# A causal convolution split between TensorE and VectorE, a shorter last doubling, and a sparse expert layer in one stream of tiles

**Trace summary.** One profiled execution on the slowest core, in us unless ns is written; L12 is line 12 of the kernel. 1 busy time (PEld: TensorE's weight loads), 2 busy tenths in 40 slices (PEclk: granted clock), 3 DMA queues, 4 the chain that ended last, 5 costly groups with the idle time before them and its releaser, 6 DMA issues. The chain is left out here.

```text
span 5217.2 us, 105214 instructions
## 1 busy us (share of the span) xinstructions
PE 4335.3 (83%) x41600; PEld 3396.4 (65%) x41676; DVE 3160.3 (61%) x5361; ACT 2315.9 (44%) x4075; POOL 1096.7 (21%) x813
## 2 busy tenths in 40 slices
PE   6999999999986337999977999998697999994167
PEld 4676767676753225888845788886485888884055
DVE  4777777777735664444343667765465667666833
ACT  2454545454523112444332666664334666662033
POOL 1334344444314420000030011100321011100022
PEclk9999999999987667999988999999798999997578
DMA  2111111111100003433100111110011111112075
GB/s 65 39 44 39 45 38 46 38 45 39 47 19 16 4 12 93 112 111 110 45 28 26 42 39 38 38 40 19 11 45 41 38 39 39 38 38 97 2 285 173
DMA packets 223148, 276.87 MB, mean 53 GB/s; under 512 B 34148, under 2 KB 192619, under 8 KB 221804
## 3 DMA queue, kind: packets, MB, share of 16 engines
q1 hardware_dynamic: 215820, 251.65, 16.3%
q0 software_dynamic: 6880, 18.85, 1.7%
HBM read 250.86 MB, written 29.88 MB: 54 GB/s over the span
## 5 line engine op out<-in xcount | busy, mean ns | idle before, releaser
L534 POOL TENSOR_TENSOR b_e_sum<-b_e_sum,b_e 128x1024 f32<-128x1024 f32 (+1 forms) x176 | 422.4, 2400 | 738.6 <-ACT b_e L740 738.6
L1247 DVE TENSOR_REDUCE b_max_parts<-b_maxima 128x4 f32<-128x1024 f32 (+1 forms) x448 | 497.7, 1111 | 112.0 <-PE b_maxima L1089 101.8
L839 DVE TENSOR_TENSOR b_eL<-b_e,b_eH 128x1024 fp32r<-128x1024 f32 (+1 forms) x208 | 446.0, 2144 | 120.5 <-ACT b_eH L743 119.1
L1216 ACT ACTIVATE b_e<-b_scores 128x1024 f32<-128x1024 f32 (+1 forms) x416 | 405.1, 1021 | 149.5 <-PE b_scores L1110 149.5
L740 ACT ACTIVATE b_e<-b_pair 128x1024 f32<-128x1024 f32 (+1 forms) x208 | 212.9, 1024 | 434.0 <-PE b_pair L603 434.0
L1259 DVE TENSOR_TENSOR b_e_of_both<-b_e 128x1024 f32<-128x1024 f32 x192 | 235.2, 1225 | 279.9 <-ACT b_e L1216 279.9
L792 DVE TENSOR_REDUCE b_max_parts<-b_pair 128x1 f32<-128x1024 f32 (+1 forms) x256 | 252.1, 987 | 209.9 <-PE b_pair L577 209.9
L603 PE MATMUL b_pair<-b_qH,b_kHX 128*128 128x512 f32 (+1 forms) x832 | 346.2, 416 | 5.0 <-DVE b_qS L807 2.6
L1062 PE MATMUL b_kv<-b_cX,b_w_hi 128*128 128x256 f32 (+1 forms) x896 | 260.4, 302 | 94.5 <-ACT b_values L1202 72.2
L1106 PE MATMUL b_scores<-b_q_of_pair,b_keys 32*128 32x128 f32 x6656 | 315.2, 301 | 8.8 <-ACT b_e L1216 7.5
L180 PE MATMUL b_proj<-w_out,feat_T 128*128 128x256 f32 (+1 forms) x528 | 144.2, 421 | 189.3 <-PEq L87 189.3
(11 more groups left out here) (542 smaller groups left out, 11724.1 us busy)
## 6 DMA issues: line engine op xcount, KB each, us to landing
b_raw<-in_ctx_tiles_dram SPq DMA_DIRECT2D x192, 256.0 KB, 2.8
b_raw<-in_ctx_tiles_dram SPq DMA_DIRECT2D x208, 224.0 KB, 2.5
b_w<-in_l_experts_dram SPq DMA_DIRECT2D x64, 384.0 KB, 10.8
b_ctx_for_stats<-in_ctok_dram SPq DMA_DIRECT2D x96, 193.0 KB, 2.5
b_ctx_tok<-in_ctok_dram SPq DMA_DIRECT2D x96, 192.0 KB, 2.7
b_xT<-in_ctxT_dram SPq DMA_DIRECT2D x48, 256.0 KB
slots_x<-zero_rows SPq DMA_DIRECT2D x94, 128.0 KB, 1.8
b_x_in<-slots_x SPq DMA_DIRECT2D x94, 128.0 KB, 2.9
```

Of the source, the lines that this page charges most:

```text
L534: nc.gpsimd.tensor_tensor(es[0:KT[n], u, :], es[0:KT[n], u, :], e[0:KT[n], s, :], ALU.add).then_inc(es_added, 1)
L839: nc.vector.tensor_tensor(eL[r, s, :], e[r, s, :], eH[r, s, :].bitcast(F32), ALU.subtract).then_inc(eL_ready, 1)
L1216: nc.scalar.activation(e[0:n, s, o, :].rearrange("p (c r n) -> p r c n", c=KD, r=PAIRS), Q[0:n, :, o, :, :], ACT.Exp).then_inc(exp_done, 1)
L1247: nc.vector.tensor_reduce(mx[:, half * 4:half * 4 + 4, (v + ahead) % VISITS], M[:, :, :].rearrange("p x (y n) -> p (x y) n", y=2)[:, :, 0: ...
```

**Timings so far.**

| what | us |
|---|---|
| median of 3 runs (lowest, highest) | 5233.93 (5224.27, 5236.92) |
| profiled execution, its own time | 5219.0 |
| its span | 5217.2 |
| VectorE ends the convolution kernel K | 4829.8 |
| ScalarE begins the convolution block | 4830.3 |
| ScalarE waits for the last shift | 101.5 |
| last weight transfer of the second expert group issued | 5096.3 |
| one weight transfer (384 KB), issue to landing, median | 10.8 |
| last matmul of the sparse layer ends | 5184.4 |

**Task.**

```python
def s4d_kernel(log_dt, log_A_real, A_imag, C_real, C_imag, length):
    dt = jnp.exp(log_dt)[:, None]
    A = -jnp.exp(log_A_real) + 1j * A_imag
    dtA = A * dt
    C = (C_real + 1j * C_imag) * (jnp.exp(dtA) - 1.0) / A
    t = jnp.arange(length, dtype=jnp.float32)
    vand = jnp.exp(dtA[:, :, None] * t)
    return 2.0 * jnp.einsum('dn,dnl->dl', C, vand).real
...
# causal convolution over the 64 positions, per channel d:
#   y[b, n, d] = sum over s <= n of K[d, s] * x[b, n - s, d]
# then Gelu, and a projection W with bias b, added to x
...
out0 = _moe_group(x2, router_w0, wg0, wu0, wd0, TOP_K)   # 32 experts, 2 chosen per token
out1 = _moe_group(x2, router_w1, wg1, wu1, wd1, TOP_K)   # another 32 experts
out = (out0 * TOP_K + out1 * TOP_K) / (TOP_K + TOP_K)
```

**Modification.** The last doubling computes only the real part. The convolution of chunk 1 becomes, for each shift, a matmul with a diagonal matrix that ScalarE makes from the identity and K, accumulated in PSUM, with x laid out by time; chunk 0 stays on VectorE, with two accumulators that alternate and are added at the end, and each shift touches only the positions that it reaches. The sparse layer runs the 94 tiles of both groups through its stages as one stream, with six y buffers for four and four spare weight buffers for three.

```diff
--- before.py
+++ after.py
@@ -2314,15 +2314,17 @@
                 spare = (v[F], w[F], th[F], em1[F])
                 product(Vr[:, :, 0, :], Vi[:, :, 0, :], cre[F], cim[F], qr[F], qi[F], spare)
                 n = 1
-                while n < SEQ:
+                while 2 * n < SEQ:
                     yr, yi = (x[:, :, :].unsqueeze(2).to_broadcast([P, KD, n, N2]) for x in (zr, zi))
                     product(Vr[:, :, n:2 * n, :], Vi[:, :, n:2 * n, :], Vr[:, :, 0:n, :], Vi[:, :, 0:n, :], yr, yi,
                             [x[:, :, 0:n, :] for x in temps])
                     n *= 2
-                    if n < SEQ:
-
-                        product(u[F], qr[F], zr[F], zi[F], zr[F], zi[F], spare)
-                        together(nc.vector.tensor_copy(zr[F], u[F]), nc.vector.tensor_copy(zi[F], qr[F]))
+                    product(u[F], qr[F], zr[F], zi[F], zr[F], zi[F], spare)
+                    together(nc.vector.tensor_copy(zr[F], u[F]), nc.vector.tensor_copy(zi[F], qr[F]))
+                yr, yi = (x[:, :, :].unsqueeze(2).to_broadcast([P, KD, n, N2]) for x in (zr, zi))
+                together(nc.vector.tensor_tensor(temps[0][:, :, :, :], Vr[:, :, 0:n, :], yr, ALU.mult),
+                         nc.vector.tensor_tensor(temps[1][:, :, :, :], Vi[:, :, 0:n, :], yi, ALU.mult))
+                together(nc.vector.tensor_tensor(Vr[:, :, n:SEQ, :], temps[0][:, :, :, :], temps[1][:, :, :, :], ALU.subtract))
                 chain.step(nc.vector.tensor_reduce(kern[:, :, :], Vr[:, :, :, :], AX.X, ALU.add))
                 ts(kern[:, :, :], kern[:, :, :], 2.0, None, ALU.mult, ALU.bypass)
 
@@ -2333,10 +2335,15 @@
 def causal_convolution_block(nc, m, t, kern):
 
     ctx, sb, ps, sem = scope(nc, m)
+    DIAGS = 4
     with ctx:
-        xpad = sb("xpad", [P, KD, BATCH, 2 * SEQ])
-        y = sb("y", [P, KD, TOK])
-        loaded, padded, zeroed, summed, copied = (sem(x) for x in ("loaded", "padded", "zeroed", "summed", "copied"))
+        y = sb("y", [P, 2, TOK])
+        xs = sb("x_by_time", [P, SEQ, BATCH])
+        diag = sb("diagonals", [P, DIAGS, P])
+        y_ps = ps("y_ps", [P, SEQ, BATCH])
+        loaded, cleared = sem("loaded"), sem("cleared")
+        summed, joined = [sem(f"summed{k}") for k in range(2)], sem("joined")
+        by_time, diag_ready, multiplied = sem("by_time"), sem("diag_ready"), sem("multiplied")
         with engines_block(nc, m) as block:
 
             @block.sync
@@ -2347,35 +2354,51 @@
 
             @block.gpsimd
             def _(pool):
-                for c in range(KD):
-                    nc.gpsimd.memset(xpad[:, c, :, 0:SEQ], 0.0).then_inc(padded, 1)
-                nc.gpsimd.memset(y[:, :, :], 0.0).then_inc(zeroed, 1)
+                nc.gpsimd.memset(y[:, 1, :].rearrange("p (b n) -> p b n", b=BATCH)[:, :, 0:1], 0.0).then_inc(cleared, 1)
+
+            @block.tensor
+            def _(pe):
+                pe.wait_ge(by_time, 1)
+                half = SEQ // 2
+                for s in range(SEQ):
+                    pe.wait_ge(diag_ready, s + 1)
+                    for first in (0, half):
+                        a = max(first, s)
+                        if a >= first + half:
+                            continue
+                        last = nc.tensor.matmul(y_ps[:, a:first + half, :].rearrange("p n b -> p (n b)"), diag[:, s % DIAGS, :],
+                                                xs[:, a - s:first + half - s, :].rearrange("p n b -> p (n b)"),
+                                                start=(s == 0), stop=(s == first + half - 1))
+                    last.then_inc(multiplied, 1)
 
             @block.scalar
             def _(act):
-                for c in range(KD):
-                    nc.scalar.copy(xpad[:, c, :, SEQ:2 * SEQ], m.xnT[:, c, :].rearrange("p (b n) -> p b n", b=BATCH)).then_inc(copied, 1)
-                for c in range(KD):
-                    act.wait_ge(summed, KD * SEQ + 2)
-                    nc.scalar.activation(m.featT[:, c, :], y[:, c, :], ACT.Gelu)
+                nc.scalar.copy(xs[:, :, :], m.xnT[:, 1, :].rearrange("p (b n) -> p n b", b=BATCH)).then_inc(by_time, 1)
+                for s in range(SEQ):
+                    if s >= DIAGS:
+                        act.wait_ge(multiplied, s - DIAGS + 1)
+                    nc.scalar.activation(diag[:, s % DIAGS, :], m.ident[:, :], ACT.Copy, scale=kern[:, 1, s:s + 1]).then_inc(diag_ready, 1)
+                act.wait_ge(multiplied, SEQ)
+                nc.scalar.activation(m.featT[:, 1, :].rearrange("p (b n) -> p n b", b=BATCH), y_ps[:, :, :], ACT.Gelu)
+                act.wait_ge(joined, 1)
+                nc.scalar.activation(m.featT[:, 0, :], y[:, 0, :], ACT.Gelu)
 
             @block.vector
             def _(dve):
-                dve.sem_inc(summed, 2)
-                dve.wait_ge(copied, KD)
-                dve.wait_ge(padded, KD)
-                dve.wait_ge(zeroed, 1)
-                for first in range(0, SEQ, TAPS):
-
-                    reach = SEQ - first
-                    with dve.Fori(0, TAPS) as i:
-                        s = i + first
-                        for c in range(KD):
-                            dve.wait_ge(summed, s * KD + c + 1)
-                            hold_waits(dve, m)
-                            yc = y[:, c, :].rearrange("p (b n) -> p b n", b=BATCH)[:, :, first:SEQ]
-                            nc.vector.scalar_tensor_tensor(yc, xpad[:, c, :, bass.ds(SEQ - i, reach)],
-                                                           kern[:, c, bass.ds(s, 1)], yc, ALU.mult, ALU.add).then_inc(summed, 1)
+                dve.wait_ge(cleared, 1)
+                x = m.xnT[:, 0, :].rearrange("p (b n) -> p b n", b=BATCH)
+                for s in range(SEQ):
+                    part = y[:, s % 2, :].rearrange("p (b n) -> p b n", b=BATCH)[:, :, s:SEQ]
+                    if s < 2:
+                        nc.vector.tensor_scalar(part, x[:, :, 0:SEQ - s], kern[:, 0, s:s + 1], None,
+                                                ALU.mult).then_inc(summed[s], 1)
+                        continue
+                    dve.wait_ge(summed[s % 2], s // 2)
+                    nc.vector.scalar_tensor_tensor(part, x[:, :, 0:SEQ - s], kern[:, 0, s:s + 1], part,
+                                                   ALU.mult, ALU.add).then_inc(summed[s % 2], 1)
+                for k in range(2):
+                    dve.wait_ge(summed[k], SEQ // 2)
+                nc.vector.tensor_tensor(y[:, 0, :], y[:, 0, :], y[:, 1, :], ALU.add).then_inc(joined, 1)
 
 
 MASKED = -30000.0
@@ -3040,7 +3063,7 @@
     N, NE = 64, 32
     G = 2 * TT
     W = 6 * P
-    X, Y, R, SPARE = 8, 4, 8, 3
+    X, Y, R, SPARE = 8, 6, 8, 4
     ctx, sb, ps, sem = scope(nc, m)
     with ctx:
         w_gate, rev = sb("gate", [P, KD, N]), sb("rev", [P, NE])
@@ -3093,11 +3116,10 @@
 
         def each_tile(stages):
 
-            for g in range(2):
-                for j in range(GROUP_TILES + 3):
-                    for behind, stage in stages:
-                        if 0 <= j - behind < GROUP_TILES:
-                            stage(g, j - behind)
+            for n in range(2 * GROUP_TILES + 3):
+                for behind, stage in stages:
+                    if 0 <= n - behind < 2 * GROUP_TILES:
+                        stage(*divmod(n - behind, GROUP_TILES))
 
         def tokens():
             return [(n, k) for n in range(TT) for k in range(2)]
@@ -3126,17 +3148,16 @@
                     sp.wait_ge(y_ready, n + 1)
                     sp.dma_start(slots_y[g][j * P:(j + 1) * P, :], y[:, n % Y, :]).then_inc(y_stored[n % Y], 16)
 
-                for g in range(2):
-                    for j in range(X):
-                        load_x(g, j)
-                    for j in range(GROUP_TILES + 3):
-                        if j + X < GROUP_TILES:
-                            load_x(g, j + X)
-                        if j >= 3:
-                            store_y(g, j - 3)
-                            e = j - 3 - 15 + SPARE
-                            if g == 0 and SPARE <= e < NE:
-                                sp.dma_start(w[:, e - SPARE, :], t["l_experts"][NE + e]).then_inc(w_in[1], 16)
+                for n in range(X):
+                    load_x(0, n)
+                for n in range(2 * GROUP_TILES + 3):
+                    if n + X < 2 * GROUP_TILES:
+                        load_x(*divmod(n + X, GROUP_TILES))
+                    if n >= 3:
+                        store_y(*divmod(n - 3, GROUP_TILES))
+                        e = n - 3 - 15 + SPARE
+                        if SPARE <= e < NE:
+                            sp.dma_start(w[:, e - SPARE, :], t["l_experts"][NE + e]).then_inc(w_in[1], 16)
                 for k in range(Y):
                     sp.wait_ge(y_stored[k], 16 * len(range(k, 2 * GROUP_TILES, Y)))
```

**Outcome.** The edit saved 0.86% of the run time.

| | before | after |
|---|---|---|
| median of 4 runs, us (lowest, highest) | 5229.1 (5219.56, 5236.92) | 5185.97 (5172.62, 5190.18) |
| ratio, 95% interval | | 0.9914 (0.9887 to 0.9941) |
| span of the profiled execution | 5217.2 | 5170.8 |

What follows compares the result with a forecast made beforehand. The prediction took the convolution to be bound by VectorE alone, with PE idle beside it. Savings of 40 + 1.5 + 5 + 5 = 51.5 us, all on the path, gave 5182 us, range 5170 to 5200.

Steps and rivals of the forecast that it cites:

- four terms of the forecast, 40, 1.5, 5 and 5 us: Savings claimed in the convolution, the projection, the last doubling and the sparse layer, in that order; sum 51.5 us.
- The convolution, 40 us saved with PE setting the end: Convolution stage: half of VectorE's list goes to PE, whose work ends the stage at 67 us instead of 107.1.
- an unmeasured estimate for short matmuls held up by their weight loads: Convolution, PE's list: 5 us added for short matmuls that wait for their weight loads.
- two Gelus of 1 us: End of the convolution stage: two Gelus of 1 us each follow PE's list.
- The last doubling, 5 us and not 6.6: K block: three of six operations go, 6.6 us, but zeroing transfers issued until 4824.8 limit the saving to 5.
- The seam between the expert groups, 5 us with the weights in the way: Sparse layer: one stream closes PE's break between groups, but the wait for the last weight leaves 5 us saved.
- the 8 us allowed for one stream without the wait: Sparse layer: one stream of tiles could save 8 us, before the second group's wait for its last weight.
- PE, now warm, saves 1.5 us more in the projection: Projection after the convolution: PE arrives warm from its new work, saving 1.5 us.
- The way to a slower kernel that the forecast named: Convolution: clock stays at 1.2 GHz, matmuls take 112 us, seam stays, kernel ends near 5240 us; chance of slower 0.02.

**Why the prediction was nearly right, and where a step of it failed.**

The forecast was 5182 us, from a sum of 51.5 us; the changed kernel took 5185.97 us, ratio 0.9914 (0.9887 to 0.9941), 43 us less than before by the medians of that comparison (5229.1). The main cause is the convolution stage: it went from 107.1 to 66.3 us, and with the new convolution alone the kernel took 5191.27 us against 5232.9, ratio 0.9925 (0.9909 to 0.9942), 41.6 us less. By stages the four terms of the forecast, 40, 1.5, 5 and 5 us, came out as 40.8, -1.7, 5.0 and 3.7, about 4 us short in all. That the total missed by about the same 4 us is partly luck: the medians are known to some 14 us either way (31 to 59 us saved), and the profiled stages give 47.4 us where the medians give 43.

**The convolution, 40 us saved with PE setting the end: right, 40.8.** PE's list was forecast at 62.9 us, 5 of them an unmeasured estimate for short matmuls held up by their weight loads, and took 60.0. The granted clock was 0.50 for about 3.8 us and then 1.00 until the end. The columns at full clock, 55.9 us, plus about 2 us for the slow start leave some 2 us for short matmuls. The weight loads do hold these up (they were busy 3.95 of 4.00 us while the last but a few of them ran), but the 5 us was too much. Two omissions made up for it, which is luck. ScalarE's table load for Gelu (1.28 us), which before lay hidden in the wait for VectorE, began only 0.4 us before PE's last matmul ended, and Gelu of the PSUM half took 1.89 us instead of 1.05. From PE's last matmul to the first projection matmul it was 3.9 us where two Gelus of 1 us were counted. The Trainium skill's page "ScalarE: Activation LUTs", section "What ACT_TABLE_LOAD costs", gives about 1283 ns for the load; the trace agrees with its 1.28.

**What the prediction did not separate.** It gave the whole saving to the move of half the work to PE. With both chunks left on VectorE, but with two accumulators, exact reach and no padding, the stage took 88.4 us: 18.7 of the 40.8 us come from the form of VectorE's work, 22.1 from the split on top of it. In the old form VectorE began its shifts 4.8 us into the stage, after the memsets; in the new form 0.8 us.

**The last doubling, 5 us and not 6.6: right.** The forecast capped the gain at the 5 us between the end of the zeroing queue and VectorE's end, below the 6.6 of the operations saved. The K block went from 51.8 to 46.8 us. VectorE's own end came 6.6 us nearer to the start of the block, but the queue that issues the zeroing transfers was still at work 1.7 us behind it, and the next block began 0.4 us after the queue. With the convolution of before put back and the rest kept, the block took 46.8 us again, with the queue last once more.

**The seam between the expert groups, 5 us with the weights in the way: right in kind, 3.7 in size.** The 94 tiles went from 168.0 to 164.3 us. The up projections on either side of the seam stand 5.7 us apart instead of 10.1 (the forecast's 9.7 was counted from the second half of a tile's matmuls). PE's wait of 3.9 us is released by the last weight transfers. The mis-sized term is the arrival of those weights: one more spare buffer brought the last issue one tile forward, but it still took 6.0 us to land, and PE stood long enough for its first matmuls behind the wait to run at half speed again (2.07 us for four that take 1.03). When the second group's first tile waited for only 24 of 32 weights, no matmul stopped at the seam and the tiles took 158.8 us instead of 164.3. That is 9.2 us less than before, so the 8 us allowed for one stream without the wait were about right.

**"PE, now warm, saves 1.5 us more in the projection": failed.** The projection took 13.0 us against 12.4 before, and all from its first matmul to the first tile of the sparse layer 80.8 against 79.1. PE had been busy for 60 us, but it then stood idle for 3.9 us, and the granted clock fell in that stretch: it was still 1.00 after 1.3 us of it, 0.65 on average over the next 2 us and 0.50 when the projection began. It then took about 4.8 us to rise. The Trainium skill's page "TensorE: Matmul & The Clock Gate", section "Part 1: The HAM clock gate (the "warmup" mystery)", says that the array runs at 1.2 GHz when it has been idle and at 2.4 GHz once busy; the trace agrees on the two levels, 0.50 and 1.00, but not every idle stretch here ended at the lower one. In one execution with one Gelu moved ahead, which left 2.2 us of idle time, the clock stayed at 1.00 and the projection took 10.6 us, 1.8 less than before: the size of the step was about right, but the warm PE that it needed was lost in the wait for the two Gelus. Nor is the difference of 1.7 us a cost of the new convolution: with the old convolution and the other two parts the same stretch took 81.1 us. The profile of before, 79.1, was the one in which the clock rose after 3.7 us and then held: 0.6 of the 1.7 us lie in the projection, 1.1 in the 16 transposes behind it, which took 3.7 us there and 4.8 in the changed kernel, where the clock had fallen again.

**The way to a slower kernel that the forecast named** needed the granted clock at 0.50 through the whole convolution. It was there for about 3.8 us in the changed kernel, and for about 5.9 us in the run of the new convolution alone.

**What to carry to other kernels.**

When one engine runs a long list of small operations on the critical path, price two remedies apart: the form of the list (exact extents, no memsets ahead, independent accumulators, of which the runs price only the three together) and giving a share to an idle engine; here they were worth 18.7 and 22.1 us. A diagonal matmul is a usable way to scale by channel and accumulate, at 1.68 ns a float32 column here, if the diagonals can be made faster than PE uses them. Before a saving is counted, look for what else ends at the same barrier (here a queue issuing transfers), and don't count on a full clock behind a barrier where PE stands idle: here it was lost in all three stretches of 3.9 us behind a busy PE and in, or right behind, five of seven of 2.3 us.

**What the runs showed of the hardware that was not expected.**

- The length of an idle stretch of PE doesn't tell by itself whether the clock falls in it. Between projection and transposes PE stood idle for 2.3 us in all seven profiles. The clock fell in five, among them the changed kernel, during the stretch or within 0.3 us of its end, and the 16 transposes took 4.7 to 4.8 us; it held in two, the kernel before and the one with a Gelu moved ahead, and they took 3.7. The five had run at 0.50 for 4.8 to 5.8 us at the start of the projection, the kernel before for 3.7, and the one with the Gelu moved ahead not at all. What decides is not settled by these runs. The windows of the changed kernel and of the kernel before:

```profile
4907.20:4909.20 2.00, 1.16 (x5) 0.75 (x6) 1.95 (x7) 0.51 (x2) 0.00 (x0) 0.62 0.00 0
```

```profile
4951.00:4953.00 2.00, 0.76 (x4) 0.41 (x4) 1.69 (x7) 0.64 (x3) 0.00 (x0) 1.00 0.00 0
```

- Rearranging reads and writes cost ScalarE close to a factor of two. The copy that lays 128x1024 float32 out by time, reading with a stride of 64 elements, took 1.97 us; the two copies in order, of before, took 1.99 together. Gelu with such a strided output took 1.89 us, in order 1.05 (though the first also reads PSUM and not SBUF). The Trainium skill's page "SBUF — State Buffer", section "Door 1: The DMA port swizzle (why `[64,N]` ≈ `[32,N]`)", says that an access that crosses to a new 16-byte line pays; the copy agrees with that.
- The same instructions ahead of the changed stages ended up to 18.5 us apart from profile to profile. An effect of 5 us has to be read inside its stage, or needs many runs.
